# A graph-attention layer on eight cores: the edge matrix laid out as contiguous half chunks, and whole chunks read from two places

## The chip, the cores and the metric

The kernel runs on the 8 cores of one Trainium2 chip, the same program on each core with its own rows of the graph. The metric is the device time of the slowest core, in microseconds; lower is better.

## The reference

8192 nodes with 256 features each (`x`), and an 8192 x 8192 matrix of edges `adj` in int32 (0 or 1). One layer of graph attention, then a residual and a layer norm:

```python
H = x @ W_fc + b_fc
s_src, s_dst = H @ w_att[:256], H @ w_att[256:]
scores = s_src[:, None] + s_dst[None, :] + b_att
scores = where(adj > 0, scores, -1e9)
out = layernorm(x + softmax(scores, axis=1) @ H)
```

Each core computes 1024 of the 8192 output rows, so it needs its 1024 x 8192 edges (33.6 MB in int32) and all 8192 nodes (8.4 MB).

## The kernel before

**What is computed how.** Within a row of the softmax the term `s_src` cancels, so the weight of node j is `exp(s_dst[j])` for every row. The kernel scales each node by this weight (tile `G`, split into a high and a low float16 part), turns edges into a float16 mask of 0 and 1, and multiplies masks with `G` on TensorE, 1024 products of 128 x 128 by 128 x 257 (line 876), summed in eight PSUM banks. The product with `W_fc`, the residual and the norm stand at the end of the program. A general path for extreme scores exists and is not taken here.

**Blocks and chunks.** The 8192 columns of edges are 16 blocks of 512 (`NB`), the core's 1024 rows two halves of 512 (`HALVES`). A block and a half make a chunk: 128 partitions x 2048 int32 (`CW`), 1 MB. The 32 chunks are gone through in the order `CHUNKS`. On the chip, a partition holds for four tiles of 128 columns the 512 rows each. Chunks 0 to 20 are loaded whole, in one DMA of 128 rows of 8 KB; chunks 21 to 31 (`SPLIT_FROM`) in two pieces of 512 KB, each 128 rows of 4 KB (`PIECES_AT`, `PW` is 1024). Of this, the host lays out `adjT` in memory as the DMAs will read it: a slot of 128 x 2304 int32 for each chunk (`PITCH`), where a whole chunk has its rows of 8 KB at a pitch of 9 KB, and a split chunk has its two pieces one behind the other, each contiguous.

**The ring of raw edges.** All loads are issued by SyncE, in the order of the chunks (lines 383 to 400), with the 16 node blocks (512 KB each, rows of 4 KB, line 378) between them at the places in `LOADED_AT`. Edges land in one of five slots of `raw` (`RAW`). Before SyncE issues chunk n it waits until the mask of chunk n - 5 has been made:

```python
elif n > RAW:
    sp.wait_ge(*mask_made(n - RAW))
...
sp.dma_start(raw[:, n % RAW, first:end], edges(n, piece)).then_inc(raw_there(n, piece)[0], 16)
```

**What takes them.** ScalarE makes the masks (line 508) in parts of 128 x 1024 or 128 x 512, after the semaphore of the chunk or piece (`raw_there`); the mask of chunk 0 is made by VectorE (line 725). Masks stand in six slots (`MSK`), which TensorE frees. ScalarE also makes the high part of `G` (line 488), VectorE the low part (line 638), the scores of nodes (line 596) and sums. GpSimd raises the weights (line 454). SyncE issues the four stores at the end (line 354).

**Lines of the change.** `edges` (369 to 375) gives the source of a load; it is used at line 393 (chunk 0), line 400 (all others) and line 416 (general path). Lines 1036 to 1042 lay out the memory on the host.

Of the kernel before, what the change touches and what calls it, by code (L numbers as in the profile page):

```python
# [17 lines left out]
P = 128  # L18
# [8 lines left out]
HALVES = 2  # L27
# [3 lines left out]
JT = 4  # L31
NB = N // P // JT
NT = NB * JT
CW = JT * HW
XW = JT * D
PITCH = CW + P * 2
PT = JT // 2
PW = PT * HW
SIDE = 384
# [9 lines left out]
RAW, MSK, GR = 5, 6, 4  # L49


CHUNKS = [(b, h) for b in range(NB - LAST_BLOCKS) for h in range(HALVES)]
CHUNKS += [(b, h) for h in range(HALVES) for b in range(NB - LAST_BLOCKS, NB)]
NCH = len(CHUNKS)
# [10 lines left out]
PIECES_AT = {n: (0, CW) if n < SPLIT_FROM else (0, PW, CW) for n in range(NCH)}  # L65
# [44 lines left out]
def build(nc, x_nodes, adjT, W_att, out):  # L110
    with ExitStack() as ctx:
        def sb(name, shape, dt=F32):
            return ctx.enter_context(nc.sbuf_tensor(name, shape, dt))

        def sem(name):
            return ctx.enter_context(nc.semaphore(name))
# [3 lines left out]
        raw = sb("raw", [P, RAW, CW], I32)  # L120
# [52 lines left out]
        raw0_in = sem("raw0_in")  # L173
# [31 lines left out]
        gen_raw_in = [sem("gen_raw_in0"), sem("gen_raw_in1")]  # L205
# [3 lines left out]
        def mask_made(n, part=-1):  # L209

            return mask_set, MASKS_MADE[n] if part < 0 else MASKS_MADE[n - 1] + part + 1

        def raw_there(n, piece):

            if piece:
                return raw_rest_in[n % RAW], 16 * sum(m % RAW == n % RAW for m in range(SPLIT_FROM, n + 1))
            return raw_in[n % RAW], 16 * (n // RAW + (n % RAW > 0))
# [130 lines left out]
        def store(sp, f, r0, r1, done):  # L348
            on_dve = sum(not on_act(r) for r in range(r1))
            if any(not on_act(r) for r in range(r0, r1)):  # L350
                sp.wait_ge(f.out_dve, on_dve)
            if r1 > on_dve and any(on_act(r) for r in range(r0, r1)):
                sp.wait_ge(f.out_act, r1 - on_dve)
            sp.dma_start(out[:, r0 * D:r1 * D], y[:, r0:r1, :].rearrange("p r d -> p (r d)")).then_inc(done, 16)
# [4 lines left out]
        @contextmanager  # L359
        def general_path(engine, ahead, name, again):  # L360

            engine.br_cond(again == 0, name, block.end_bb).branch_hint(ahead)
            with nc.body(name, valid_engines=[engine.engine]):
                yield
                engine.br(block.end_bb)

        @block.sync
        def _(sp):
            def edges(n, piece):

                b, h = CHUNKS[n]
                if len(PIECES_AT[n]) == 2:
                    return adjT[b, h].rearrange("(p w) -> p w", p=P)[:, 0:CW]
                first, end = PIECES_AT[n][piece:piece + 2]
                return adjT[b, h, P * first:P * end].rearrange("(p w) -> p w", p=P)

            def load_nodes(q):
                sp.dma_start(x_all[:, q * JT:(q + 1) * JT, :], x_nodes[q].rearrange("p (t d) -> p t d", t=JT))\
                  .then_inc(x_in[q], 16)

            sp.dma_start(consts[:, :], W_att).then_inc(consts_in, 16)
            load_nodes(0)
            for n, (b, h) in enumerate(CHUNKS):
                if n:
                    for q in LOADED_AT[n]:
                        if q != NB - 1:
                            load_nodes(q)
                if n == RAW:
                    sp.wait_ge(mask0_set, JT)
                elif n > RAW:  # L390
                    sp.wait_ge(*mask_made(n - RAW))
                if n == 0:
                    sp.dma_start(raw[:, 0, :], edges(n, 0)).then_inc(raw0_in, 16)
                    for q in LOADED_AT[0]:
                        load_nodes(q)
                else:
                    for piece, (first, end) in enumerate(zip(PIECES_AT[n], PIECES_AT[n][1:])):
                        if piece and NB - 1 in LOADED_AT[n]:
                            load_nodes(NB - 1)
                        sp.dma_start(raw[:, n % RAW, first:end], edges(n, piece)).then_inc(raw_there(n, piece)[0], 16)  # L400
            ahead = sp.mark_branch_hint_location()
            store(sp, fast, 0, IT, stored)
            store(sp, fast, IT, RT - 2, stored)
            store(sp, fast, RT - 2, RT - 1, stored)
            store(sp, fast, RT - 1, RT, stored)
            sp.wait_ge(flag_set, 1)
            again = sp.value_load(flag[0:1, 0:1], min_val=0, max_val=1)
            with general_path(sp, ahead, "general_sp", again):
                for h in range(HALVES):
                    for step in range(2 * NB):  # L410
                        n = 2 * NB * h + step
                        if n >= 2:
                            sp.wait_ge(gen_raw_used, n - 1)
                        at = AT[(step % NB, h)]
                        for piece, (first, end) in enumerate(zip(PIECES_AT[at], PIECES_AT[at][1:])):
                            sp.dma_start(raw[:, n % 2, first:end], edges(at, piece)).then_inc(gen_raw_in[n % 2], 16)
                store(sp, slow, 0, RT, gen_stored)
                sp.wait_ge(gen_stored, 16)

# [637 lines left out]
```

## Time and profile before

| | us |
|---|---|
| median of 3 runs | 155.87 |
| the runs | 155.87, 156.74, 154.84 |
| profiled execution, span of the slowest core (core 6) | 154.0 |
| profiled execution, spans of the eight cores | 152.2 to 154.0 |
| TensorE busy | 136.6 |
| ScalarE busy | 116.0 |
| VectorE busy | 115.9 |
| GpSimd busy | 27.3 |

The page gives no device time of the profiled execution beside its span. PE is TensorE, PEld its weight load, ACT ScalarE, DVE VectorE, POOL GpSimd, SP SyncE. "raw<-in_adjT" is a load of edges, "x_all<-in_x_nodes" one of nodes. A packet is what one DMA engine moves as a unit; for the loads here it is one row, and each DMA adds 16 small ones for its semaphore. HBM was read for 42.21 MB at a mean of 281 GB/s over the span.

### The profile page before, as it was taken

Reading aid. Unit: us, or ns where it says so; the run is one execution under the profiler, and the core shown is the slowest. Engines: PE = TensorE matmul, PEld = TensorE weight load, DVE = VectorE, ACT = ScalarE, POOL = GpSimd, SP = SyncE. Lnnn points to the kernel's source line nnn. Section 1 sums busy time; section 2 is a strip of 40 time slices with the busy share of each in tenths; the row PEclk is TensorE's granted clock in tenths of the full one; section 3 lists DMA queues with packets and bytes.
Section 4 is the critical chain, followed back from the end, with each engine's and each line's share of the span. In section 5 each row is a group of like instructions: output and inputs, shape, how many; then the busy total and the mean of one; then the engine's idle time right before and its main releaser. Section 6 shows DMA issues by size and latency. Waiting matters only on the chain.

```text
span 154.0 us, 3328 instructions; the slowest of 8 cores (152.2 to 154.0 us)
## 1 busy us (share of the span) xinstructions
PE 136.6 (89%) x1191; PEld 116.8 (76%) x1191; DVE 115.9 (75%) x400; ACT 116.0 (75%) x186; POOL 27.3 (18%) x53
## 2 busy tenths in 40 slices
PE   7968839957999878999999999999999999999950
PEld 7857628746888667888888788888886877899830
DVE  1379496697639399889897989895967759758791
ACT  3244669587999784989979689999886899864540
POOL 4300300500070000071000050025000700005260
PEclk9999999999999999999999999999999999999995
DMA  5999999999999999999999999999999997000024
GB/s 158 234 313 304 343 346 321 335 330 349 332 330 326 333 361 330 347 332 318 344 341 334 342 326 318 352 330 334 320 345 333 326 343 252 34 0 0 26 121 139
DMA packets 9235, 43.50 MB, mean 283 GB/s; under 512 B 1024, under 2 KB 1280, under 8 KB 6528
## 3 DMA queue, kind: packets, MB, share of 16 engines
q1 hardware_dynamic: 9216, 43.26, 84.5%
q8 instruction: 10, 0.16, 0.4%
q14 instruction: 9, 0.07, 0.2%
HBM read 42.21 MB, written 1.05 MB: 281 GB/s over the span
## 4 chain that ended last, share of the span: by engine, by line
DMA 67%; PE 12%; ACT 7%; DVE 6%; issue 3%; POOL 1%; SPq 1%; ACTq 0%; POOLq 0%
DMA raw<-in_adjT 67%; PE banks L876 7%; ACT mask L508 6%; DVE G L638 2%; PE banks L293 2%; PE banks L299 2%; ACT G L488 2%; PE banks L266 1%; DVE mask L725 1%; POOL e L454 1%; DVE xsum L665 1%; DVE y L309 1%; DVE stats L314 1%; POOL rstd L327 0%; SPq L400 0%
## 5 line engine op out<-in xcount | busy, mean ns | idle before, releaser
L876 PE MATMUL banks<-G,mask 128*128 128x257 f16 x1024 | 117.8, 273 | 9.5 <-ACT mask L508 5.6
L876 PEld LDWEIGHTS banks<-G,mask 128*128 128x128 f16 x1024 | 98.2, 97 | 26.4 <-issue 9.6
L508 ACT ACTIVATE mask<-raw,step_bias 128x1024 f16<-128x1024 int32 (+1 forms) x71 | 70.2, 1033 | 15.7 <-DMA raw<-in_adjT 15.4
L454 POOL TENSOR_TENSOR e<-euler,above 128x4 f32<-128x4 f32 (+1 forms) x15 | 18.2, 1225 | 99.0 <-DVE above L623 99.0
L638 DVE SCALAR_TENSOR_TENSOR G<-x_all,e,G 128x256 f16<-128x256 f32 x64 | 26.9, 481 | 8.3 <-ACT G L488 8.3
L488 ACT ACTIVATE G<-x_all,e 128x256 f16<-128x256 f32 x64 | 27.2, 496 | 3.2 <-POOL e L454 2.6
L596 DVE CUSTOM_DVE_ANT_0 junk_dve<-x_all,wd 128x256 bf16<-128x256 f32 x60 | 21.6, 420 | 0.6 <-DMA x_all<-in_x_nodes 0.4
L646 DVE TENSOR_SCALAR banks<-banks,e 128x257 f32<-128x257 f32 x28 | 11.7, 486 | 8.7 <-PE banks L876 4.9
L665 DVE TENSOR_TENSOR xsum<-xsum,x_all 128x1024 f32<-128x1024 f32 x14 | 17.1, 1220 | 0.0
L498 ACT ACTIVATE banks<-banks,e 128x257 f32<-128x257 f32 x28 | 10.6, 435 | 0.1
L327 POOL TENSOR_TENSOR rstd<-mv,mhalf 128x1 f32<-128x1 f32 x8 | 4.5, 566 | 21.3 <-DVE mv L318 21.2
L858 PE MATMUL banks<-warm 128*128 128x128 f16 x71 | 5.8, 250 | 1.1 <-DVE warm L713 1.1
L858 PEld LDWEIGHTS banks<-warm 128*128 128x128 f16 x71 | 5.3, 114 | 1.1 <-DVE warm L713 1.1
L340 ACT ACTIVATE y<-y,shift_out,rstd 128x256 f32<-128x256 f32 x6 | 3.6, 599 | 3.2 <-POOL shift_out L335 3.2
L613 DVE TENSOR_REDUCE top<-banks 128x1 f32<-128x128 f32 x8 | 2.3, 290 | 4.7 <-PE banks L862 4.7
L596 DVE DVE_READ_ACCUMULATOR2_ANT s_dst<- 128x1 f32 x64 | 5.3, 82 | 0.0
L309 DVE SCALAR_TENSOR_TENSOR y<-banks,rden,xb 128x256 f32<-128x256 f32 x8 | 3.8, 474 | 1.9 <-PE banks L293 1.3
L862 PE MATMUL banks<-diag,ones 128*128 128x128 f32 x16 | 3.5, 300 | 1.4 <-DVE diag L609 1.3
L862 PEld LDWEIGHTS banks<-diag,ones 128*128 128x128 f32 x16 | 2.4, 189 | 2.4 <-DVE diag L609 2.4
L299 PE MATMUL banks<-consts,ZT 128*128 128x256 f32 x16 | 4.0, 384 | 0.0
L314 DVE BATCH_NORM_STATS2 stats<-y 128x6 f32<-128x256 f32 x8 | 3.4, 428 | 0.3
L758 DVE TENSOR_TENSOR xb<-x_all,bx 128x256 f32<-128x256 f32 x8 | 3.4, 419 | 0.0
(85 smaller groups left out, 73.1 us busy)
## 6 DMA issues: line engine op xcount, KB each, us to landing
raw<-in_adjT SPq DMA_DIRECT2D x21, 1024.0 KB, 17.4
raw<-in_adjT SPq DMA_DIRECT2D x22, 512.0 KB, 16.5
x_all<-in_x_nodes SPq DMA_DIRECT2D x16, 512.0 KB, 17.0
out<-y SPq DMA_DIRECT2D x1, 512.0 KB, 3.6
consts<-in_W_att SPq DMA_DIRECT2D x1, 259.5 KB, 2.6
out<-y SPq DMA_DIRECT2D x1, 256.0 KB, 3.3
out<-y SPq DMA_DIRECT2D x2, 128.0 KB, 2.6
```

What stands on the lines that cost most here:

```text
L299: last = nc.tensor.matmul(y_bank(r), ZT[:, r % 2, k * P:(k + 1) * P], Wsb[:, k, :], start=(k == 0), stop=(k == KD - 1))
L454: nc.gpsimd.tensor_tensor(e[:, cols], euler[:, 0:JT + with_factor], above[:, cols], ALU.pow).then_inc(e_set, 1)
L488: nc.scalar.activation(g_slot(b)[:, t, 0, 0:D], x_all[:, b * JT + t, :], ACT.Copy, scale=e[:, at:at + 1])\
L498: nc.scalar.activation(bank(r)[:, 0:E1], bank(r)[:, 0:E1], ACT.Copy, scale=e[:, rescale(s)])\
L508: nc.scalar.activation(mask[:, n % MSK, at], raw[:, n % RAW, at], ACT.Sigmoid, bias=step_bias[:, 0:1], scale=200.0).then_inc(mask_set, 1)
L596: nc.vector.tensor_tensor_reduce(out=junk_dve[:, t % 2, :], in0=x_all[:, t, :], in1=vector, scale=1.0, scalar=0.0, op0=ALU.mult, op1=ALU.a ...
L638: nc.vector.scalar_tensor_tensor(out=g[:, t, 1, 0:D], in0=x_all[:, j, :], scalar=e[:, at:at + 1], in1=g[:, t, 0, 0:D], op0=ALU.mult, op1=A ...
L646: nc.vector.tensor_scalar(bank(r)[:, 0:E1], bank(r)[:, 0:E1], e[:, rescale(s)], None, ALU.mult)\
L665: nc.vector.tensor_tensor(xsum[:, :, :], first, x_all[:, q * JT:(q + 1) * JT, :], ALU.add).then_inc(xsum_set, 1)
L858: nc.tensor.matmul(bank(5)[:, 0:P], warm16[:, :], warm16[:, :], start=True, stop=True)
L862: nc.tensor.matmul(side(SPREAD_BANK[s]), ones[:, :], diag[:, :], start=(s == 0), stop=True, skip_group_check=True).then_inc(top_mm, 1)
L876: return nc.tensor.matmul(bank(h * IT + i)[:, 0:E1], mask[:, n % MSK, at:at + P], g_slot(b)[:, t, part, 0:E1], start=(b == 0 and t == 0 an ...
```

## The change

`adjT` loses its padding and becomes an array of chunk, half, partition and 1024 elements. Every half chunk, whether its chunk is loaded whole or in pieces, is one contiguous 512 KB, with rows of 4 KB. A whole chunk is still one DMA; its source is now an access of partition, half, element, so that the 8 KB of one partition come from two rows of 4 KB that lie 512 KB apart. The destination in `raw` is the same as before, written as partition, half, element. Split chunks were read from contiguous 512 KB before and still are. Order, waits, semaphores and the number of DMAs stay as they were.

```diff
-PITCH = CW + P * 2
...
             def edges(n, piece):
 
-                b, h = CHUNKS[n]
+                pieces = adjT[n].rearrange("j p w -> p j w")
                 if len(PIECES_AT[n]) == 2:
-                    return adjT[b, h].rearrange("(p w) -> p w", p=P)[:, 0:CW]
-                first, end = PIECES_AT[n][piece:piece + 2]
-                return adjT[b, h, P * first:P * end].rearrange("(p w) -> p w", p=P)
+                    return pieces
+                return pieces[:, piece, :]
+
+            def halves(slot):
+                return raw[:, slot, :].rearrange("p (j w) -> p j w", w=PW)
...
-                    sp.dma_start(raw[:, 0, :], edges(n, 0)).then_inc(raw0_in, 16)
+                    sp.dma_start(halves(0), edges(n, 0)).then_inc(raw0_in, 16)
...
-                        sp.dma_start(raw[:, n % RAW, first:end], edges(n, piece)).then_inc(raw_there(n, piece)[0], 16)
+                        sp.dma_start(halves(n % RAW) if end - first == CW else raw[:, n % RAW, first:end], edges(n, piece)).then_inc(raw_there(n, piece)[0], 16)
...
-        laid = np.zeros((NB, HALVES, P * PITCH), edges.dtype)
+        laid = np.empty((NCH, JT // PT, P, PW), edges.dtype)
         for n, (b, h) in enumerate(CHUNKS):
-            if len(PIECES_AT[n]) == 2:
-                laid[b, h].reshape(P, PITCH)[:, 0:CW] = whole[b, h]
-            else:
-                for first, end in zip(PIECES_AT[n], PIECES_AT[n][1:]):
-                    laid[b, h, P * first:P * end] = whole[b, h, :, first:end].reshape(-1)
+            laid[n] = whole[b, h].reshape(P, JT // PT, PW).transpose(1, 0, 2)
```

The load in the general path (line 416) changes in the same way.

## Rows read from the trace of the kernel before

**Rows 1.** Cores: span from first to last instruction, mean granted TensorE clock.

```profile
core 5: 152.2 us, clock 0.999
core 6: 154.0 us, clock 0.990
```

**Rows 2.** The page: TensorE's share; DMA busy tenths and GB/s in 40 slices.

```profile
PE 136.6 (89%) x1191; PEld 116.8 (76%) x1191; DVE 115.9 (75%) x400; ACT 116.0 (75%) x186; POOL 27.3 (18%) x53
DMA  5999999999999999999999999999999997000024
GB/s 158 234 313 304 343 346 321 335 330 349 332 330 326 333 361 330 347 332 318 344 341 334 342 326 318 352 330 334 320 345 333 326 343 252 34 0 0 26 121 139
```

**Rows 3.** The page: the chain that ended last, shares of the span by engine.

```profile
DMA 67%; PE 12%; ACT 7%; DVE 6%; issue 3%; POOL 1%; SPq 1%; ACTq 0%; POOLq 0%
```

**Rows 4.** Waits of the engines: total us, times, longest.

```profile
ACT mask L508 <- DMA raw<-in_adjT: 15.4, 19, 2.4
```

**Rows 5.** Waits of SyncE's queue: total us, times, longest.

```profile
SPq L400 <- ACT mask L508: 86.4, 26, 5.8
```

**Rows 6.** The page: DMA issues with count, size, median us to landing.

```profile
raw<-in_adjT SPq DMA_DIRECT2D x21, 1024.0 KB, 17.4
raw<-in_adjT SPq DMA_DIRECT2D x22, 512.0 KB, 16.5
```

**Rows 7.** Windows of core 6: busy us and instructions by engine, clock, DMA share, GB/s.

```profile
core 6: us, PE busy (x) PEld busy (x) DVE busy (x) ACT busy (x) POOL busy (x), PEclk, DMA share, GB/s
4.00:8.00 4.00, 3.86 (x37) 3.44 (x36) 1.57 (x9) 1.04 (x3) 1.24 (x3) 1.00 0.97 232
12.00:40.00 28.00, 21.91 (x189) 18.14 (x190) 21.66 (x92) 20.20 (x32) 3.35 (x3) 1.00 1.00 334
40.00:50.00 10.00, 10.00 (x92) 8.77 (x91) 6.37 (x23) 9.33 (x14) 3.16 (x3) 1.00 1.00 326
50.00:60.00 10.00, 8.54 (x76) 7.02 (x75) 7.52 (x29) 6.47 (x10) 0.00 (x0) 1.00 1.01 341
90.00:100.00 10.00, 10.00 (x93) 8.73 (x91) 9.47 (x32) 9.54 (x18) 2.18 (x2) 1.00 1.01 333
```

**Rows 8.** DMA packets of core 6, 8 to 92 us, then 92 to 128 us.

```profile
DMA packets 4760, 28.02 MB, mean 334 GB/s; under 512 B 528, under 2 KB 528, under 8 KB 2161
...
DMA packets 3287, 12.01 MB, mean 334 GB/s; under 512 B 367, under 2 KB 367, under 8 KB 3282
```

**Rows 9.** The same two stretches as windows, cores 4 and 7.

```profile
core 4: us, PE busy (x) PEld busy (x) DVE busy (x) ACT busy (x) POOL busy (x), PEclk, DMA share, GB/s
8.00:92.00 84.00, 74.10 (x670) 63.28 (x668) 67.25 (x238) 67.01 (x104) 12.20 (x11) 1.00 1.00 333
92.00:128.00 36.00, 35.65 (x315) 30.32 (x312) 28.95 (x94) 33.01 (x55) 5.96 (x4) 1.00 1.00 337
...
core 7: us, PE busy (x) PEld busy (x) DVE busy (x) ACT busy (x) POOL busy (x), PEclk, DMA share, GB/s
8.00:92.00 84.00, 76.27 (x686) 65.06 (x685) 68.32 (x245) 66.94 (x104) 12.20 (x11) 1.00 0.99 334
92.00:128.00 36.00, 35.47 (x319) 30.89 (x317) 29.41 (x95) 33.48 (x56) 5.96 (x4) 1.00 1.00 332
```

**Rows 10.** SyncE's issues by line: ns min/median/max, first and last start.

```profile
L400 SPq DMA_DIRECT2D raw<-in_adjT x42: 327/328/712, 2.6 to 119.0; - x42
...
L378 SPq DMA_DIRECT2D x_all<-in_x_nodes x16: 412/528/1259, 1.2 to 99.4; - x16
```

**Rows 11.** SyncE's timeline at the start, first and last of thirteen issues: start, us.

```profile
0.72 0.39 SPq L381 DMA_DIRECT2D consts<-in_W_att  x1
...
8.20 1.26 SPq L378 DMA_DIRECT2D x_all<-in_x_nodes  x1
```

## What was predicted before the run

> **What bounds the kernel now.** I read the views from the outside in: spans of the cores, busy shares and slices, the chain, the waits, then stretches of the span by window. All eight cores end within 1.8 us of each other at a granted clock of 0.99 or more, so one profile stands for all [rows 1]. The slices show that TensorE is the busiest engine by its share, 89%, but that the row of the DMA engines reads 9 from the second slice to the thirty-fourth and their GB/s row stays within 318 to 361 from the fifth slice to the thirty-third [rows 2]. The chain that ended last says the same: 67% of it is edges on their way into raw, 12% TensorE [rows 3]. The reader should see that ScalarE waits 15.4 us for raw before its mask-making [rows 4], while SyncE waits 86.4 us for ScalarE to free a slot of raw [rows 5]. These two are one ring: slots come free, are filled again some 17 us later [rows 6], and the 16 DMA engines are never without work in between (share 1.00, [rows 7]).
>
> So the rate at which edges come in sets the time from about 8 to 128 us. TensorE is close behind: in a stretch without starvation it gets through 92 or 93 products in 10 us, which is its pace at full clock, and between 12 and 40 us it gets through 189 in 28 us [rows 7]. A few per cent more bandwidth would therefore be used, since TensorE idles most before 90 us; a few per cent less would be paid in full. After 130 us no edges are left and nothing of this edit is at work.
>
> **The rate, and what a row's size does to it.** The kernel before already contains both layouts. From 8 to 92 us whole chunks come in rows of 8 KB with 1 KB of padding between them, beside node blocks in rows of 4 KB; from 92 to 128 us all is rows of 4 KB out of contiguous 512 KB, which is what the edit makes of every half. The packet counts of core 6 show this switch: of 4760 packets in the first stretch 2161 are under 8 KB, in the second 3282 of 3287 [rows 8]. The rates of the two stretches on that core are 334 and 334 GB/s [rows 8]; on the eight cores the first stretch has 333 or 334 and the second 332 to 337, and the two cores at the ends are core 4 (333, then 337) and core 7 (334, then 332) [rows 9]. This is the number on which I rest most: same data path, same depth of queue, other rows, same rate.
>
> **The change part by part.**
> - *Rows of the 21 whole chunks, 8 KB to twice 4 KB.* 21 issues of 1024 KB [rows 6] are 22.0 MB. Of the first stretch's 28.0 MB the rows of 8 KB are (4760 - 2161) x 8 KB = 21.3 MB, 76% [rows 8], so a difference of 1 GB/s in the stretch is 1.3 in the whole chunks. Mean of the two end cores: 333.5 against 334.5, so whole chunks now run at about 333.2 and would run at 334.5: 22.02 MB / 333.2 = 66.1 us, 22.02 / 334.5 = 65.8 us, a gain of 0.3 us. By core 4 alone (331.8 to 337) it would be 66.4 - 65.3 = 1.1 us of gain; by core 7 alone (334.6 to 332) 66.3 - 65.8 = 0.5 us of loss. I take 0.3 and keep -1.1 and +0.5 as ends.
> - *The HBM side of that rate.* What no row of before shows is a single DMA that reads two places 512 KB apart in turn, nor the tensor without its padding (33.6 MB a core instead of 37.7), which also shifts where it lies against the other inputs. Bounds from the nearest rows: the best and the worst slice that held only rows of 4 KB, 352 and 318 GB/s [rows 2], the 25th to the 33rd slice. 22.02 / 352 = 62.6 us, 3.5 us less than 66.1; 22.02 / 318 = 69.2 us, 3.1 us more. I take the middle, as whole windows of 10 us already lie at 326 and 341 with the old layout [rows 7], and these swings average out over 66 us.
> - *The start.* From 4 to 8 us the rate is only 232 GB/s [rows 7]. If the padded rows caused that, the edit could give back 4 us x (334 - 232) = 0.41 MB, or 1.2 us; if nothing changes, 0. I take 0: node blocks, already contiguous rows of 4 KB, are read in the same stretch and before, and the first four microseconds are no faster.
> - *SyncE's issues.* The count of issues stays at 21 and 22 [rows 6], with the same semaphores and the same order; each of the 21 has twice the rows to describe. Issues of L400 take 0.33 us in the middle of the span, up to 0.71 us at the start; those of the node blocks 0.41 at least [rows 10]. If every whole chunk took 0.71, that is 21 x 0.38 = 8 us more of SyncE, spread over 90 us in which it waits 86.4 us for slots [rows 5]. An issue is 0.4 us later, then, and it lies some 17 us ahead of its landing [rows 6]; what hides it is the queue. At the start thirteen issues run from 0.7 to 9.5 us without a break [rows 11], five of them chunks; with 0.7 us more for each of these the last would end near 13.0. By then 9.2 MB are issued, and the first three slices (158, 234 and 313 GB/s for 3.85 us each, [rows 2]) move 2.7 MB of them by 11.6, so some 6 MB still stand in the queue. Cost 0; without the queue's cover it would be the 0.4 us of an issue, once per slot that came late.
> - *Rows in flight.* Five slots of 256 rows were already in flight in the stretch of halves, at share 1.00 and 16.5 us to landing where whole chunks took 17.4 [rows 6, 9]. Cost 0.
> - *Everything behind raw* (ScalarE's masks, products, the end) reads the same bytes at the same places in SBUF, and a whole chunk still reports by one semaphore. No part of it moves.
>
> Sum: -0.3 us. The profiled span is 154.0 us, and the page gives no time around it; the median shown, 155.87, lies 1.9 us above. With nothing changed around the span I forecast 153.7 for it, and 155.87 - 0.3 = 155.6 for the time.
>
> **Rivals.**
> *A, faster: HBM likes contiguous chunks.* If rows without padding read better whenever whole megabytes are asked for, the rate of the whole stage rises to that of the best slice of halves, 352: 3.5 us less, 152.4. For it: the slow start, and idle time of TensorE that would absorb it (21.9 of 28 us busy, [rows 7]). Against it: the stretch of halves has had this layout for 36 us and runs at the same mean [rows 8, 9]; a common ceiling of some 335 on every one of the eight cores does not look like one of layout. It takes 341 or more (64.6 us) to be seen as faster.
> The Trainium skill, page "HBM Reference", section "Specifications (TRN2)", puts a core's part of its shared stack at about 358 GB/s; the 334 here are 93% of that, and by this ceiling, as an estimate, the whole stage could take 61.5 us, 4.6 us less.
>
> *B, slower: the two places collide.* The two rows of each partition now lie 512 KB apart, a power of two, where the 9 KB pitch of before walked evenly. If both places fall on the same parts of the memory, reads queue on them, the whole stage drops to the worst slice, 318, and the time goes to 155.87 + 3.1 = 159.0. It decides from 326 GB/s down (67.5 us, +1.4). Where it strikes, ScalarE's wait for raw (15.4 us) grows by the same amount. For it: only that padding and step are the two things that before does not test together. Against it: rows of 4 KB are contiguous within each half, so 16 engines spread over it as in the stretch of halves.
> The Trainium skill, page "DMA: Bandwidth & Descriptors", section "Latency and other measured facts", reports copies with a row pitch of 512 KiB at 207 GB/s and advises to pad by a few KiB or to lay tiles out contiguously; no run here shows such a drop, and if the rule held for a step between two halves the whole stage would take 106 us, an estimate that I give little weight, since by the same rule's last words each half is laid out well.
>
> **How the numbers follow.** A measurement of this kernel can tell about 1% from no change, 1.6 us; the three runs shown lie 1.9 us apart. Forecast (the rate stays, within -1.1 and +0.5): 0.63. A: 0.22. B: 0.15. These are also the chances of within 1%, faster and slower. The predicted time is the forecast's, 155.6. Forecast alone with the runs' own spread: 154.3 to 157.0. To leave out no more than 2 in 10 the range goes most of the way to A (152.4) and somewhat towards B (159.0): 153.2 to 157.7.
>
> **What would show it.** After: 21 issues of 1024 KB as before, under-8-KB packets up by 2 x 2688 to about 11,900 and hardly any at 8 KB; if whole chunks still show rows of 8 KB, the change does not do what it says. GB/s from 8 to 92 us at 333 to 336 shows the main step right; 341 or more shows A; 326 or less, with a longer wait of mask L508 for raw, shows B. Median issue of L400 under 0.7 us and time to landing near 17 us show the queue's cover intact; DMA shares under 0.95 between 12 and 120 us would show it gone. A rate from 4 to 8 us well above 232 shows the start mis-sized. The forecast is wrong if the time leaves 154.3 to 157.4.

## The result, and the profile after

The change makes the kernel slower: 157.53 us (median of 4 runs, 157.29 to 158.75) against 155.73 us for the kernel before (4 runs, 154.84 to 156.74). The ratio is 1.0128, with an interval of 1.0087 to 1.0169; a second set gave 1.0194 (1.0147 to 1.0240). That is 2.0 to 3.0 us. Ratios and intervals, here and below, leave out runs in a slower state that the chip shows in some executions (the one profile taken in it, that of `sbuf8`, reads the same on the cores of both dies). The time lies inside the stated range (153.2 to 157.7), but the forecast was "within 1%", a little faster: the sign was missed, and 157.53 is above both upper ends that the prediction gives its forecast, 157.0 and 157.4.

The page of the changed kernel, slowest core (core 2), answers to [rows 2, 3, 6]: GB/s in 40 slices, packets by size over the whole span, the chain, the issues with us to landing.

```profile
span 155.4 us, 3328 instructions; the slowest of 8 cores (154.2 to 155.4 us)
...
GB/s 137 246 325 327 342 341 306 321 365 321 340 344 301 357 312 291 327 344 323 313 356 334 327 337 335 334 331 320 311 336 313 349 343 276 32 0 0 2 135 146
DMA packets 11923, 43.50 MB, mean 280 GB/s; under 512 B 1024, under 2 KB 1280, under 8 KB 11904
...
DMA 56%; PE 16%; ACT 11%; DVE 7%; issue 3%; POOL 3%; SPq 2%; ACTq 0%; POOLq 0%
...
raw<-in_adjT SPq DMA_DIRECT2D x21, 1024.0 KB, 17.0
raw<-in_adjT SPq DMA_DIRECT2D x22, 512.0 KB, 16.5
```

The change did what it says: 11,904 packets under 8 KB, 21 issues of 1 MB, the same bytes. Where the time went is in the rates by stretch, the answer to [rows 7 to 9]. Windows of cores 2, 4 and 7 (busy us by engine, clock, DMA share, GB/s), for core 2 with two short ones between:

```profile
core 2: us, PE busy (x) PEld busy (x) DVE busy (x) ACT busy (x) POOL busy (x), PEclk, DMA share, GB/s
4.00:8.00 4.00, 3.90 (x23) 3.61 (x24) 2.03 (x11) 0.77 (x2) 1.72 (x4) 1.00 0.96 252
12.00:40.00 28.00, 22.31 (x183) 18.06 (x181) 20.65 (x89) 19.52 (x32) 3.35 (x3) 0.94 1.01 335
20.00:22.90 2.90, 0.00 (x0) 0.00 (x0) 2.87 (x13) 1.27 (x3) 0.00 (x0) 1.00 1.02 335
22.90:26.30 3.40, 3.20 (x16) 2.26 (x17) 2.16 (x12) 3.40 (x7) 0.00 (x0) 0.50 1.03 307
8.00:92.00 84.00, 74.64 (x666) 63.06 (x664) 65.83 (x236) 65.54 (x101) 10.87 (x10) 0.98 1.00 329
92.00:128.00 36.00, 35.13 (x312) 29.85 (x310) 28.26 (x90) 32.05 (x54) 7.30 (x6) 1.00 1.01 331
...
core 4: us, PE busy (x) PEld busy (x) DVE busy (x) ACT busy (x) POOL busy (x), PEclk, DMA share, GB/s
8.00:92.00 84.00, 74.77 (x659) 62.89 (x659) 65.34 (x238) 64.26 (x100) 10.02 (x9) 0.98 1.00 327
92.00:128.00 36.00, 36.00 (x325) 31.32 (x323) 29.89 (x95) 33.38 (x56) 8.14 (x6) 1.00 1.01 333
...
core 7: us, PE busy (x) PEld busy (x) DVE busy (x) ACT busy (x) POOL busy (x), PEclk, DMA share, GB/s
8.00:92.00 84.00, 72.64 (x655) 61.45 (x653) 65.18 (x236) 65.18 (x101) 10.38 (x10) 1.00 1.00 328
92.00:128.00 36.00, 36.00 (x325) 31.33 (x323) 29.82 (x93) 33.12 (x57) 7.77 (x6) 1.00 1.00 330
```

The DMA engines are as busy as before (share 1.00) and move less: core 4 has 327 where it had 333 in the first stretch and 333 where it had 337 in the second, core 7 has 328 and 330 where it had 334 and 332 [rows 9]. Between 12 and 40 us nothing is lost yet (335 on core 2; 334 on core 6 before, [rows 7]; 335 and 336 as the means of eight cores). As the mean of the eight cores the first stretch has 328.3 where it had 333.4, which over its 28.0 MB [rows 8] is 1.3 us, and the second 331.4 where it had 335.0, which over 12.0 MB is 0.4 us more. In the second stretch the edit changed nothing in the form of a load. The last edges land at 134.5 us in place of 132.7, also means: 1.8 us later, as much as the time lost.

Another candidate is in these lines. The granted TensorE clock of core 2 is 0.94 from 12 to 40 us, where it was 1.00 in every core of before: after 2.9 us without a product it stood at its lower level, 1.2 GHz, from 22.9 to 26.3 us, and then rose again. Six of the eight cores show this. It doesn't account for the loss: `pack8` below has 0.94 or less in the same stretch on seven cores and loses 0.4%, and kernels without any TensorE work lose 2.2 us.

The waits moved less than the rates (all engines, total us, times, longest; then SyncE's queue):

```profile
ACT mask L509 <- DMA raw<-in_adjT: 15.6, 17, 2.8
PE banks L877 <- ACT mask L509: 8.7, 7, 3.3
...
SPq L401 <- ACT mask L509: 78.5, 26, 4.8
```

ScalarE's wait for raw is 15.6 us where it was 15.4 [rows 4], on another core, so the loss can't be read from this wait. TensorE waits 8.7 us for masks, not 5.6. SyncE waits 78.5 us for slots, not 86.4 [rows 5]; its 64 issues take 41.9 us in all, not 29.7. Its timeline at the start (start, us) and the durations of its loads (ns min/median/max) answer to [rows 10, 11]:

```profile
6.15 3.62 SPq L379 DMA_DIRECT2D x_all<-in_x_nodes  x2
9.81 1.61 SPq L401 DMA_DIRECT2D raw<-in_adjT  x1
11.46 3.24 SPq L379 DMA_DIRECT2D x_all<-in_x_nodes  x1
14.74 1.84 SPq L401 DMA_DIRECT2D raw<-in_adjT  x1
...
L401 SPq DMA_DIRECT2D raw<-in_adjT x42: 327/368/2787, 2.6 to 121.0; - x42
```

The last of the thirteen first issues ends at 14.7 us, where it ended at 9.5, and single issues last up to 3.2 us: SyncE stands in them. The first chunk of the second round is issued 3 us later than before (14.74 against 11.73 us). Whether this or the rate costs the time is the first thing that the experiments had to tell apart.

The last piece of edges on the chain that ended last, before on core 6 and then after on core 2 (start, us):

```profile
105.71 19.19 DMA raw<-in_adjT
...
96.44 16.73 DMA raw<-in_adjT
```

The edges lead the chain to 124.9 us before, but only to 113.2 after; from there on TensorE, masks and weights make it up.

### The profile page after: what moved, and what is told of

Its sections match the earlier page's. It is cut to its first block, busy times and chain, and to the rows that moved or that the text cites. A ratio compares the mean times of both kernels' runs of the same rounds, so it can differ in the third digit from the quotient of the medians.

```text
span 155.4 us, 3328 instructions; the slowest of 8 cores (154.2 to 155.4 us)
## 1 busy us (share of the span) xinstructions
PE 138.2 (89%) x1191; PEld 118.0 (76%) x1191; DVE 115.8 (75%) x400; ACT 115.8 (74%) x186; POOL 27.3 (18%) x53
## 2 busy tenths in 40 slices
DMA packets 11923, 43.50 MB, mean 280 GB/s; under 512 B 1024, under 2 KB 1280, under 8 KB 11904
## 3 DMA queue, kind: packets, MB, share of 16 engines
q1 hardware_dynamic: 11904, 43.26, 85.4%
## 4 chain that ended last, share of the span: by engine, by line
DMA 56%; PE 16%; ACT 11%; DVE 7%; issue 3%; POOL 3%; SPq 2%; ACTq 0%; POOLq 0%
DMA raw<-in_adjT 56%; PE banks L877 11%; ACT mask L509 9%; POOL e L455 2%; ACT G L489 2%; PE banks L292 2%; PE banks L298 2%; DVE G L639 2%; SPq L379 1%; PE banks L265 1%; DVE junk_dve L597 1%; DVE xsum L666 1%; PE banks L863 1%; DVE y L308 1%; DVE stats L313 1%
## 5 line engine op out<-in xcount | busy, mean ns | idle before, releaser
L877 PE MATMUL banks<-G,mask 128*128 128x257 f16 x1024 | 119.1, 275 | 10.0 <-ACT mask L509 8.7
L509 ACT ACTIVATE mask<-raw,step_bias 128x1024 f16<-128x1024 int32 (+1 forms) x71 | 70.1, 1033 | 15.8 <-DMA raw<-in_adjT 15.6
```

The costliest lines, as they stand in the source:

```text
L509: nc.scalar.activation(mask[:, n % MSK, at], raw[:, n % RAW, at], ACT.Sigmoid, bias=step_bias[:, 0:1], scale=200.0).then_inc(mask_set, 1)
L877: return nc.tensor.matmul(bank(h * IT + i)[:, 0:E1], mask[:, n % MSK, at:at + P], g_slot(b)[:, t, part, 0:E1], start=(b == 0 and t == 0 an ...
```

## The experiments

All times are compared by the ratio to runs of the kernel before on the same chip, since the medians of before on the chips used lie between 155.5 and 158.4 us. after_again, pack8, halves_padded and rows4_walk share one chip (before: 155.5); first10, last11, rows2_walk and two_issues another (158.0); loads8, both kernels loads4 and nodes_paired a third (155.5); the rest a fourth (158.4). The one trace of before belongs to the first comparison, so GB/s are best compared between kernels of one chip. Theories at the start: **P**, the place (the tensor without padding); **S**, the step of 512 KB within a DMA; **R**, rows (2688 more of them). R was later split into **rate** (a row costs DMA time) and **start** (SyncE's long issues).

| kernel | more packets of edges than before | ratio to before, interval |
|---|---|---|
| the change | 2688 | 1.0128 (1.0087 to 1.0169) |
| after_again | 2688 | 1.0194 (1.0147 to 1.0240) |
| pack8 | 0 | 1.0036 (1.0012 to 1.0060) |
| halves_padded | 2688 | 1.0181 (1.0140 to 1.0222) |
| rows4_walk | 2688 | 1.0205 (1.0163 to 1.0248) |
| two_issues | 2688 | 1.0140 (1.0093 to 1.0188) |
| first10 | 1280 | 1.0061 (1.0031 to 1.0091) |
| last11 | 1408 | 1.0099 (1.0069 to 1.0128) |
| rows2_walk | 8064 | 1.0397 (1.0349 to 1.0444) |

### Place, step or rows: after_again, pack8, halves_padded, rows4_walk

> The changed kernel once more, beside the three that follow and on their chip. All theories: 1.3% slower than before (157.5 against 155.7 us), the edges all in about 1.8 us later (bytes behind by 0.5 to 0.6 MB at 125 us), none behind at 40 us. If the lag in the first profile was chance, ratio under 1.005.

Measured: 1.0194, so the loss is no chance of one profile. Against the trace of before, the mean of the eight cores is 0.05 MB behind at 40 us and 0.4 MB at 124 us, and the last edges land 1.4 us later.

`pack8` takes away the padding alone:

```diff
-PITCH = CW + P * 2
+PITCH = CW
```

> The kernel before with the padding alone taken away: whole chunks keep rows of 8 KB, now contiguous, the tensor has 33.6 MB as in the changed kernel. Theory P (place: the tensor without padding is what reads slower): 157.5, ratio 1.012. Theory S (the step of 512 KB within one DMA collides): 155.7, ratio 1.00. Theory R (twice as many rows of 4 KB cost more): 155.7, ratio 1.00.

Measured: 1.0036 (1.0012 to 1.0060). The padding is worth about 0.6 us (0.2 to 0.9) here; place alone, theory P, does not make the 1.3 to 1.9%.

`halves_padded` has the rows and the step of the change in the padded slots of before:

```diff
-    return adjT[b, h].rearrange("(p w) -> p w", p=P)[:, 0:CW]
+    return adjT[b, h, 0:P * CW].rearrange("(j p w) -> p j w", j=2, p=P)
```

> Rows and step of the changed kernel (two contiguous halves of 512 KB, read in turn by one DMA), but each chunk in its padded slot of before, so the tensor and the start of every chunk are those of before. P: 155.7, ratio 1.00. S: 157.5, ratio 1.012. R: 157.5, ratio 1.012.

Measured: 1.0181. P falls with this.

`rows4_walk` has rows of 4 KB and no step, at an even pitch of 4.5 KB:

```diff
-    return adjT[b, h].rearrange("(p w) -> p w", p=P)[:, 0:CW]
+    return adjT[b, h].rearrange("(p j w) -> p j w", p=P, j=2)[:, :, 0:PW]
```

> Rows of 4 KB without the step: in the padded slot of before the rows of 4 KB lie at a pitch of 4.5 KB, so one DMA walks evenly through 1.15 MB with 256 rows. P: 155.7, ratio 1.00. S: 155.7, ratio 1.00. R: 157.5, ratio 1.012, with SyncE's issues at the start as long as in the changed kernel (up to 2.8 us).

Measured: 1.0205, as slow as any with rows of 4 KB. The step of 512 KB is not needed for the loss; what all the slow kernels share is the 2688 additional rows. The rates agree: from 8 to 128 us, as the mean of the eight cores, pack8 moved 334 GB/s, after_again 331, halves_padded 330 and rows4_walk 328, all on one chip. The page of rows4_walk shows the same packets as that of the change:

```profile
DMA packets 11923, 43.50 MB, mean 277 GB/s; under 512 B 1024, under 2 KB 1280, under 8 KB 11904
```

### Rate or start: first10, last11, rows2_walk, two_issues

`first10` and `last11` divide the whole chunks between the two layouts, in padded slots:

```diff
+def in_halves(n):
+    return n < 10                      # last11: 10 <= n < SPLIT_FROM
```

> Padded slots as before; chunks 0 to 9 as two contiguous halves of 4 KB rows, chunks 10 to 20 in rows of 8 KB. 1280 of the 2688 extra rows, among them all that SyncE issues at the start. Theory rate (every extra row costs DMA time, 2.7 us for 2688, so 1.0 us per 1000, wherever it lies): ratio 1.008. Theory start (SyncE stands still for up to 2.8 us in an issue while the queue is full, loads come late and this is never made up): ratio 1.017 as with all. Theory spot (a dip that all kernels with rows of 4 KB show at 52 to 64 us, where chunks 10 to 13 are under way, and little else): 1.00 to 1.005.

> The other part alone: chunks 0 to 9 in rows of 8 KB, chunks 10 to 20 as two contiguous halves. 1408 extra rows. Rate: ratio 1.009. Start: 1.00, and no issue of SyncE over 1 us. Spot: 1.012 to 1.017, with the dip at 52 to 64 us as before it.

Measured: 1.0061 and 1.0099. The two parts add up to 1.016, near the 1.018 of halves_padded, and are in the order of their rows. last11, which leaves the start as it was, bears the larger half. SyncE's issues take 31.6 us in all in it and 41.6 in first10 (means of the eight cores; before 30.7, the change 41.0), so the kernel with the long issues loses less: theory start falls. For a dip in one spot, which I had read out of the first profiles at 52 to 64 us, the intervals alone don't decide, as they reach 1.005 and 1.012. The traces do: from 50 to 65 us, as the mean of the eight cores, before moved 342 GB/s and the change 315, but first10 moved 325 and last11 326, so the dip doesn't go with the rows of chunks 10 to 20.

`rows2_walk` has rows of 2 KB at a pitch of 2.25 KB (`j=4`, `PW // 2`).

> Whole chunks in rows of 2 KB at an even pitch of 2.25 KB in the padded slot: 8064 extra rows, three times those of the kernel with rows of 4 KB at 4.5 KB (ratio 1.0205). Rate: three times its cost, 1.06, and an idle-free queue. Start: SyncE stands still longer, some 1.03 to 1.04, with the rate after 20 us as before. Spot: no clear size; if the dip is of its own kind, 1.02.

Measured: 1.0397, 6.3 us for 8064 rows, or 0.8 us per 1000, where rows4_walk had 3.2 us for 2688, or 1.2 us per 1000. More rows cost more, but less than in proportion; my 1.06 was too much. Its windows on core 0 show a low rate with the share still full, where first10 on the same chip and core has 330 and 322:

```profile
12.00:92.00 80.00, 67.81 (x583) 56.79 (x584) 58.84 (x212) 59.52 (x91) 10.01 (x9) 0.98 1.01 314
92.00:128.00 36.00, 32.43 (x284) 27.17 (x283) 29.32 (x98) 30.23 (x49) 5.21 (x5) 1.00 1.00 319
```

`two_issues` loads each whole chunk of the changed layout by two DMAs:

```diff
-    sp.dma_start(halves(n % RAW) ..., edges(n, piece)).then_inc(...)
+    for at in range(first, end, PW):
+        sp.dma_start(raw[:, n % RAW, at:at + PW], adjT[n, at // PW]).then_inc(...)
```

> The layout of the changed kernel, but every whole chunk loaded by two DMAs of 512 KB one after the other, as the split chunks are: same rows, no stepping between two places, 21 more issues. Rate: as the changed kernel, 1.013 to 1.019. Start: the same, as the rows in the queue are the same. Theory S (stepping by 512 KB), which the kernel with evenly walked rows has nearly closed: 1.00.

Measured: 1.0140. Without any stepping between two places the loss stays; S is closed.

### The loads by themselves: loads8, loads4_walk, loads4_halves, loads2_walk

These kernels keep the loads, their order and the ring of five slots, and leave out all computing; a slot is filled again once its last chunk has landed.

```diff
-    sp.wait_ge(*mask_made(n - RAW))
+    sp.wait_ge(*landed(n - RAW))
```

> The loads of the kernel before alone: the same 59 loads in the same order and ring, whole chunks in padded rows of 8 KB; a slot is refilled when its last chunk has landed, nothing is computed, and eight of the node tiles are stored. Without ScalarE's mask in the ring a slot is free sooner. If the memory or the DMA engines set the rate of 334 GB/s, the last load is in after 126 to 132 us, as in the whole kernel. If the compute engines' traffic slowed the loads, it is in earlier, by more than 3 us.

> The loads alone, whole chunks in rows of 4 KB at an even pitch of 4.5 KB. Theory rate (a row costs DMA time by itself): 2.5 to 3.3 us longer than with rows of 8 KB, as in the whole kernel. If the cost comes from how rows and the rest of the kernel interlock (SyncE late, slots late), under 1 us.

> The loads of the changed kernel alone (two contiguous halves in turn, no padding). Rate: 2.0 to 3.0 us longer than with rows of 8 KB. Interlock: under 1 us.

Measured: 138.12 us with rows of 8 KB, 140.29 with rows of 4 KB in an even walk, 140.44 in halves: 2.2 and 2.3 us more (ratios to before 0.8880, 0.9027, 0.9049, each within 0.004). So the cost stands without ScalarE, without masks and without SyncE's waits for them; interlocking with the compute engines is not its cause. In loads8 the last edges land at 131.2 us as the mean of the eight cores, within the 126 to 132 expected and 1.5 us before those of the whole kernel; in the two others 1.9 and 1.6 us later than in loads8. Windows on the slowest core of loads8 and then of loads4_walk:

```profile
12.00:92.00 80.00, 0.00 (x0) 1.00 1.00 338
92.00:124.00 32.00, 0.00 (x0) 1.00 1.00 335
...
12.00:92.00 80.00, 0.00 (x0) 1.00 1.01 332
92.00:124.00 32.00, 0.00 (x0) 1.00 1.00 336
```

Across kernels the first stretch falls from 338 to 332; within loads8 alone, the stretch of 8 KB rows and that of 4 KB rows differ by less than that (338 and 335 here; on its core 0 they were 337 and 342, the other way round). In loads4_halves the first stretch loses little and the second more: from 8 to 92 us 335 GB/s against 336 in loads8, from 92 to 124 us 333 against 339, as means of the eight cores. So there too a part of the loss falls where the loads have not changed.

> The loads alone with whole chunks in rows of 2 KB at a pitch of 2.25 KB: 8064 more rows than with 8 KB. Fixed: 504 x 9 ns = 4.5 us longer than 138.1. Proportional to the loads with rows of 4 KB (2.2 us for 2688): 6.6 us, 144.7. Memory by page or place only: no rule, 140 as with 4 KB.

Measured: ratio to before 0.9251 (0.9205 to 0.9297) against 0.8880 for loads8; at 155.5 us for before that is 5.8 us for 8064 rows, between the 4.5 of "fixed" and the 6.6 of "proportional". The two ran on different chips (146.43 us beside a before of 158.4, 138.12 beside 155.5), so the 5.8 holds as far as loads slow down from chip to chip as the whole kernel does.

### Without the memory: sbuf8 and sbuf4

All chunks are copied on the chip, from the node tiles into the slots of raw; no edges are read and nothing is computed.

```diff
-    return adjT[b, h].rearrange("(p w) -> p w", p=P)[:, 0:CW]
+    return flat[:, 0:CW]                                                       # sbuf8: rows of 8 KB
+    return flat[:, 0:2 * CW].rearrange("p (j w) -> p j w", w=CW)[:, :, 0:PW]   # sbuf4: rows of 4 KB
```

> The 43 loads of chunks without the memory: eight node blocks are loaded, then every chunk is copied into its slot out of the node tiles on the chip, whole chunks in rows of 8 KB, split ones in rows of 4 KB; nothing is computed, the edges are not read. Shows how long a DMA engine takes over a row when the HBM isn't asked. By the shortest packets seen so far (309 ns for 8 KB, 159 for 4 KB) the copies would take some 80 us, with packets close to those times.

> The same, whole chunks in rows of 4 KB. Theory fixed (a packet costs 9 ns beside its bytes, as 84, 159 and 309 ns for 2, 4 and 8 KB say, and this is all): 2688 more rows over 16 engines, 168 x 9 ns = 1.5 us longer than with rows of 8 KB. Theory memory (the cost arises at the HBM): the same time within 0.3 us. If the whole 2.2 us of the loads alone stand here too, it is the engines' but more than 9 ns a row.

Measured: 111.52 and 117.87 us. The totals contain the node loads and the waits ahead of the copies, which differ from profile to profile. The odd cores also end later than the even ones, by 1 to 4 us in sbuf8 and 2 to 8 in sbuf4, through what comes after 100 us; why is open. On the even cores alone the spans differ by 2.1 us. So I read the copies alone, in windows of core 0 (cores 2, 4 and 6 agree within 1 GB/s; the odd cores have 418 to 420 and 406 to 408 in sbuf8, 401 or 402 and 404 to 406 in sbuf4). First sbuf8, then sbuf4; the first window holds whole chunks only, the second halves, which both kernels copy in rows of 4 KB:

```profile
core 0: us, POOL busy (x), PEclk, DMA share, GB/s
28.00:68.00 40.00, 0.00 (x0) 1.00 1.01 420
76.00:92.00 16.00, 0.00 (x0) 1.00 1.02 407
...
core 0: us, POOL busy (x), PEclk, DMA share, GB/s
28.00:68.00 40.00, 0.00 (x0) 1.00 1.02 405
76.00:92.00 16.00, 0.00 (x0) 1.00 1.02 407
```

This is the cleanest reading of all. Rows of 8 KB move at 420 GB/s, rows of 4 KB at 405 or 407, in whichever kernel and window of this core. With 16 engines, 8 KB take 8192 x 16 / 420 = 312 ns as one row and 8192 x 16 / 405 = 324 ns as two, so a row costs about 12 ns beside its bytes (13 on the odd cores). The 21 whole chunks, 22.02 MB, take 52.4 us and 54.4 us: 1.9 us, with no memory asked. The theories on record were 1.5 us (fixed, at 9 ns), none (memory), and the whole 2.2 us (the engines', at more than 9 ns). It is a fixed cost of the engines, somewhat larger than the 9 ns that the packet records of 84, 159 and 309 ns (medians for 2, 4 and 8 KB) had suggested. At 12 ns, 168 rows more on each engine are 2.0 us where the loads alone lost 2.2, and 504 are 6.0 us where they lost 5.8.

The Trainium skill, page "DMA: Bandwidth & Descriptors", section "Why small descriptors are slow (HBM only)", names a fixed overhead per packet inside the engine, and holds that copies within SBUF don't suffer from small descriptors. That there is a fixed overhead agrees with these windows, in kind; that SBUF copies are free of it does not, at 405 against 420 GB/s, and the measurement decides.

### Fewer rows than before: nodes_paired and split26

If a row costs, fewer rows should gain. `nodes_paired` loads node blocks 2 to 15 in pairs, in rows of 8 KB (896 rows fewer); `split26` leaves chunks 21 to 25 whole (`SPLIT_FROM = 26`, 640 rows fewer).

> The kernel before, with node blocks 2 to 15 laid out and loaded in pairs: seven DMAs of 1 MB in rows of 8 KB for fourteen of 512 KB in rows of 4 KB, each at the place of the pair's first. 896 rows fewer. Rate, at 1.0 us per 1000 rows: 0.9 us faster than before, ratio 0.994. Against it: a pair's second block comes 1.5 us of queue earlier than needed and the edges behind it as much later; then 1.00 or slower.

> The kernel before with chunks 21 to 25 whole too: 640 rows of 4 KB fewer, the same layout for them as for chunks 0 to 20. By 1.0 us per 1000 rows 0.6 us faster, ratio 0.996. Against it: the first half of these chunks is used later, by up to 1.5 us each, where TensorE is just busy throughout; then 1.00 or up to 1.01.

Measured: nodes_paired 1.0116 (1.0084 to 1.0147), slower; split26 1.0013 (0.9981 to 1.0044), no difference. Neither beats the kernel before. In nodes_paired the rate of the first stretch is higher (core 0, 338 GB/s where no core of before had more than 334 in its trace, [rows 9]) and that of the second lower; from 8 to 128 us it is 337 against 334, as means of the eight cores:

```profile
8.00:92.00 84.00, 73.42 (x656) 62.58 (x655) 65.38 (x238) 65.88 (x101) 10.01 (x9) 0.98 1.00 338
92.00:128.00 36.00, 35.55 (x319) 30.71 (x318) 29.57 (x94) 30.97 (x52) 8.14 (x6) 1.00 1.00 327
```

But the edges come later at the start, and its chain ends with TensorE, not with the edges, from 115.67 us on:

```profile
115.67 5.51 PE banks L881 x48
121.18 0.22 PE banks L867 x2
121.40 9.01 PE banks L881 x80
130.41 0.56 PE banks L874 x6
```

My reading is that what it won in rate it lost by having TensorE's work later. That was not tested further, and the chain alone doesn't show it, since the changed kernel's chain also runs without edges from 113.2 us on.

## Why the prediction was wrong

- **What bounds the kernel: held.** The rate of the edges sets the time; 1 to 2% less of it (327 to 333 GB/s by stretch and core where 332 to 337 stood before) came out as 1.3 to 1.9% more time. Only its end is earlier than the 128 us said: after the change the chain leaves the edges at 113.2 us. (The row of the DMA engines in [rows 2] reads 9 up to the thirty-third slice, not the thirty-fourth; nothing hangs on it.)
- **"Same data path, same depth of queue, other rows, same rate": this step failed.** The term for the 21 whole chunks was -0.3 us, with bounds of -1.1 and +0.5; the loads alone measured +2.2 us, the copies on the chip +1.9 us. The rate from 8 to 92 us, 328 GB/s, lies below the 333 to 336 that were to show this step right and above the 326 that was to show B. The error was to price a row by comparing two stretches of one kernel. They differ in more than the size of rows: in the node blocks between them, in what came before, in their place in the run. loads8 shows that this comparison has no power: its stretch of 4 KB rows is as fast as that of 8 KB rows (339 and 336 GB/s as the mean of the eight cores, from 92 to 124 and from 8 to 92 us), and yet rewriting the first in rows of 4 KB makes it slower. Nor is the stretch after 92 us a constant: with the same DMAs in it, its rate on core 4 went from 337 to 333 after the change. Its place in the tensor without padding is not the reason, as pack8, which has no padding either, moved 340 there as the mean of the eight cores. The reason is open.
- **"A common ceiling does not look like one of layout": half right.** The ceiling of some 335 GB/s is not that of the engines and of SBUF alone: with no edges read from the memory the same engines copied at 420. But a ceiling elsewhere did not hide the engines' own cost per row: the 1.9 us seen without the memory stood as 2.2 us with it. That the two are the same cost is concluded from their size.
- **The unknown of the step of 512 KB (rival B): wrong mechanism, right side.** B gave slower by collision, 159.0 us. Slower it is, but rows4_walk (no step, 1.0205) and two_issues (no stepping, 1.0140) are as slow. The Trainium skill, page "DMA: Bandwidth & Descriptors", section "Latency and other measured facts", gives 207 GB/s for copies at a row pitch of 512 KiB and calls 214 full, so the 106 us that the prediction made of it, as a drop, don't follow from it; a step between two halves showed no effect here. That the time still lies in the range is luck: the range had been widened towards B, whose mechanism is not at work.
- **Rival A (contiguous chunks read faster): refuted.** pack8, contiguous and in rows of 8 KB, has 1.0036.
- **SyncE's issues: size wrong, cover right.** The bound was 0.71 us an issue, read from one core, and an end of the first issues near 13.0 us; issues took up to 3.2 us and the end was 14.7. The rate from 12 to 40 us did not suffer, as the queue's content said, and first10 against last11 shows that the start is not where the time goes.
- **The start at 232 GB/s:** 252 on core 2 after; as means of the eight cores 243 before and 233 after, with cores from 203 to 267. Taken as 0; the difference of the means would be 0.1 us.

Two things stay open: why whole kernels with 2688 more rows lose 2.0 to 3.2 us where the loads alone lose 2.2, and why the stretch of halves slows along with the stretch before it, in the whole kernel and in loads4_halves. The difference of pack8, 0.4%, was not followed up.

## What to carry to other kernels

Count the rows of a load, not only its bytes: on a path where the DMA engines are never idle, a row of 4 KB instead of half a row of 8 KB cost about 12 ns of an engine each, here 168 times on each of 16 engines. Don't price such a step by comparing two stretches of one kernel that look alike; find or make a run in which only that one thing differs, and read the rate at a full share. Contiguous memory by itself gained nothing, and fewer rows brought no gain in the two kernels tried here, where they also changed when data arrived.

## What was unexpected of the hardware

- The 12 ns beside the bytes of a row: 420 against 405 GB/s in copies on the chip, with 8 and 4 KB rows, the same in both kernels for the same size of row.
- SyncE can stand in an issue: at the start of the changed kernel for up to 3.2 us, against at most 1.3 before [rows 10] (2.7 on core 2 of before), with twice the rows in each of the first chunks; later issues take 0.37 us. In loads8, with rows of 8 KB, one near 97 us lasted 3.0 us, so the size of rows is not all of it. Much was queued each time; that this is the cause was not tested apart.
- Reading contiguous 512 KB or a walk over padded rows made no difference in time that could be told from the cost of the rows: halves_padded 1.0181, rows4_walk 1.0205, with intervals that overlap.
